# Key, value and query projections in a new order: values first, transposes of finished rows and inputs placed between the projection tiles

## What was changed

The turn now computes the values first. Two transposes stand behind every value tile: the four of the turn's own context behind `v0` and `v1`, and the twelve of the previous turn's rows (`rT`) behind `v2` to `v7`. Queries and keys follow; the four transposes of the next batch's latents stand behind `r8` and `r9`. The power is taken in three parts of 128x32 instead of one of 128x96, the part of the context's keys at the next turn's start. The last 12 row transposes are done behind the loop. Stores of values are in two halves, and queries and keys are stored in separate places. The first turn and the last have orders of their own (no rows of an earlier turn; no later latents). The diff, with removed lines and declarations left out:

```diff
@@ -1078,11 +1078,55 @@
     N = 3 * TT
     W = H2 * D2
     SW = 1024
...
+    PARTS = 3
+    def plan(earlier, ahead):
+        order = []
+        for n in range(KT):
+            order.append(("v", n))
+            if n < 2:
+                order += [("c", 2 * n), ("c", 2 * n + 1)]
+            elif earlier:
+                order += [("rT", 2 * n - 4), ("rT", 2 * n - 3)]
+        for n in range(N):
+            order.append(("r", n))
+            if ahead and n in (2 * TT, 2 * TT + 1):
+                f = 2 * (n - 2 * TT)
+                order += [("l", f), ("l", f + 1)]
+        fills, products, turned = [], 0, 0
+        for what, n in order:
+            if what in "vr":
+                fills.append((f"{what}{n}", products % 4))
+                products += 1
+            else:
+                fills.append((f"{what}{n}", 4 + turned % 4))
+                turned += 1
+        uses = [(what, n) for what, n in order if what in "lcr"]
+        return order, fills, uses
     full, free, start = banks
...
+    opening = [(f"l{f}", 4 + f) for f in range(FT)]
+    closing = [(f"rT{j}", 4 + j % 4) for j in range(N)]
+    order0, fills0, uses0 = plan(False, True)
+    order1, fills1, uses1 = plan(True, True)
+    order2, fills2, uses2 = plan(True, False)
+    before0 = plus(start, fills_of(b for _, b in opening))
+    before1 = plus(before0, fills_of(b for _, b in fills0))
+    before2 = plus(before1, fills_of((B - 2) * [b for _, b in fills1]))
+    looped = plus(before2, fills_of(b for _, b in fills2))
+    def planned(order, fills, uses, before, turn0):
+        bank_of, count, _, _ = plan_banks(fills, before)
+        return order, bank_of, lambda n, i: count(n, i - turn0), uses
+    first = planned(order0, fills0, uses0, before0, 0)
+    steady = planned(order1, fills1, uses1, before1, 1)
+    final = planned(order2, fills2, uses2, before2, B - 1)
+    bank_pre, count_pre, _, _ = plan_banks(opening, start)
+    bank_end, count_end, _, _ = plan_banks(closing, looped)
+    after = plus(looped, fills_of(b for _, b in closing))
...
+            for done in v_stored + [q_stored, k_stored]:
+                sp.sem_inc(done, 1)
+            n = f"l{FT - 1}"
+            sp.wait_ge(full[bank_pre(n)], count_pre(n, 0))
             sp.dma_start(XL[:, :, :], rows(x1_d, 1)).then_inc(x_loaded, 16)
...
+            def store_queries(i):
                 for half in range(2):
                     u = slice(half * D2, (half + 1) * D2)
...
+                    for part, qT in enumerate((qT_h, qT_l)):
+                        sp.dma_start(q_rows(i, half, part), qT[u, :, :].bitcast(F32)).then_inc(q_stored, 16)
+            def store_keys(i):
+                for half in range(2):
+                    u = slice(half * D2, (half + 1) * D2)
+                    for part, kT in enumerate((kT_h, kT_l)):
+                        sp.dma_start(k_rows(i, half, part), kT[u, :, :].bitcast(F32)).then_inc(k_stored, 16)
+            def turn(i, work):
+                order, bank_of, count, _ = work
+                for what, m in order:
+                    n = f"{what}{m}"
+                    if what == "c" and m == FT - 1 and work is not final:
+                        sp.wait_ge(full[bank_of(n)], count(n, i))
+                        sp.dma_start(XC[:, :, :], rows(ctx_d, i + 1)).then_inc(ctx_loaded, 16)
+                    elif what == "v" and m % TT == TT - 1:
+                        sp.wait_ge(free[bank_of(n)], count(n, i) + 1)
+                        half = m // TT
+                        sp.dma_start(v_rows(i, half), V[:, half * TT:(half + 1) * TT, :, :, :]
+                                     .rearrange("p k h s d -> p k (h s d)").bitcast(F32)).then_inc(v_stored[half], 16)
+                    elif what == "rT" and m == FT - 1:
+                        sp.wait_ge(free[bank_of(n)], count(n, i) + 1)
+                        store_queries(i - 1)
+                    elif what == "rT" and m == N - 1:
+                        sp.wait_ge(free[bank_of(n)], count(n, i) + 1)
+                        store_keys(i - 1)
+                    elif what == "l" and m == FT - 1:
+                        sp.wait_ge(full[bank_of(n)], count(n, i))
+                        sp.dma_start(XL[:, :, :], rows(x1_d, (i + 2) % B)).then_inc(x_loaded, 16)
+            turn(0, first)
+            with turns(nc, sp, 1, B - 1) as i:
+                turn(i, steady)
+            turn(B - 1, final)
+            n = f"rT{FT - 1}"
+            sp.wait_ge(free[bank_end(n)], count_end(n, 0) + 1)
+            store_queries(B - 1)
+            n = f"rT{N - 1}"
+            sp.wait_ge(free[bank_end(n)], count_end(n, 0) + 1)
+            store_keys(B - 1)
+            for half in range(2):
+                sp.wait_ge(v_stored[half], 16 * B + 1)
+            sp.wait_ge(q_stored, 16 * 4 * B + 1)
+            sp.wait_ge(k_stored, 16 * 4 * B + 1)
+            sp.wait_ge(x_loaded, 16 * (B + 1))
+            sp.wait_ge(ctx_loaded, 16 * B)
...
+            def low(what, f, i, at):
+                hi, lo = (lT_h, lT_l) if what == "l" else (cT_h, cT_l)
+                pool.wait_ge(th_ready, lows_before(i, what, f) + 1)
+                pool.tensor_tensor(lo[:, f, :], t_f[:, at, :], hi[:, f, :].bitcast(F32), ALU.subtract).then_inc(tl_ready, 1)
+            def invert(part, i):
+                pool.wait_ge(rb_ready, i * PARTS + part + 1)
+                r = rms[:, part * TT:(part + 1) * TT, :].rearrange("p n h -> p (n h)")
+                pool.tensor_tensor(r, r, minus_half[:, :], ALU.pow).then_inc(rms_ready, 1)
             norm["power"](pool, 0)
...
+            for f in range(FT):
+                low("l", f, 0, f % 2)
+            def turn(i, work):
+                order, bank_of, count, _ = work
+                if work is not first:
+                    invert(2, i - 1)
+                for what, m in order:
+                    if what == "c":
+                        low("c", m, i, buffer_of(work, what, m))
+                    elif what == "r" and m == TT:
+                        invert(0, i)
+                    elif what == "r" and m == TT + 1 and work is not final:
+                        norm["power"](pool, i + 1)
+                    elif what == "r" and m == 2 * TT:
+                        invert(1, i)
+                    elif what == "l":
+                        low("l", m, i + 1, buffer_of(work, what, m))
+            turn(0, first)
+            with turns(nc, pool, 1, B - 1) as i:
+                turn(i, steady)
+            turn(B - 1, final)
+            invert(2, B - 1)
...
+            def turn(i, work):
+                order, bank_of, count, uses = work
+                def wait_for_buffer(what, m):
+                    at = uses.index((what, m))
+                    if at >= 2:
+                        kind, n = uses[at - 2]
+                        if kind == "r":
+                            act.wait_ge(ssq_ready, i * N + n + 1)
+                        else:
+                            act.wait_ge(tl_ready, lows_before(i + 1 if kind == "l" else i, kind, n) + 1)
+                    elif work is first:
+                        act.wait_ge(tl_ready, at + 3)
+                    else:
+                        act.wait_ge(ssq_ready, i * N + at - 1)
+                for what, m in order:
+                    n = f"{what}{m}"
+                    b = bank_of(n)
+                    if what == "v":
+                        act.wait_ge(full[b], count(n, i))
+                        if m % TT == 0:
+                            act.wait_ge(v_stored[m // TT], i * 16 + 1)
+                        act.activation(V[:, m, :, 0, :], bank[b][:, :].rearrange("p (h d) -> p h d", h=H2), ACT.Copy)\
+                           .then_inc(vh_ready, 1)
+                    elif what == "r":
+                        act.wait_ge(full[b], count(n, i))
+                        act.activation(R[:, m, :], bank[b][:, :], ACT.Copy).then_inc(free[b], 1)
+                        act.wait_ge(free[b], count(n, i) + 1)
+                        wait_for_buffer(what, m)
+                        act.activation(sq[:, buffer_of(work, what, m), :], R[:, m, :], ACT.Square).then_inc(sq_ready, 1)
+                    elif what == "rT":
+                        turned_high(m, b, count(n, i), i - 1)
+                    else:
+                        wait_for_buffer(what, m)
+                        weigh(what, m, b, count(n, i), buffer_of(work, what, m))
+            turn(0, first)
+            with turns(nc, act, 1, B - 1) as i:
+                turn(i, steady)
+            turn(B - 1, final)
+            for j in range(N):
+                n = f"rT{j}"
+                turned_high(j, bank_end(n), count_end(n, 0), B - 1)
...
+            def mean_square(part, i):
+                dve.wait_ge(ssq_ready, i * N + (part + 1) * TT)
+                p = slice(part * TT, (part + 1) * TT)
```

(195 more changed lines are left out.)

52 lines of the change are left out of this document (5 added, 47 removed).

## The program it belongs to

```python
def _L0_xattn_ref(x, latents, mask, ln_x_g, ln_x_b, ln_l_g, ln_l_b, q_gamma, k_gamma, W_q, W_kv, W_out, b_out):
    def rmsnorm(x, gamma):
        n = jnp.linalg.norm(x, axis=-1, keepdims=True) * x.shape[-1] ** (-0.5)
        return x / jnp.maximum(n, RMS_EPS) * gamma
    xn = layernorm(x, ln_x_g, ln_x_b)
    ln = layernorm(latents, ln_l_g, ln_l_b)
    q = ln @ W_q
    kv = jnp.concatenate([xn @ W_kv, ln @ W_kv], axis=1)
    k, v = (kv[..., :INNER], kv[..., INNER:])
    q, k, v = (to_heads(q), to_heads(k), to_heads(v))
    qn = rmsnorm(q, q_gamma) * SCALE
    kn = rmsnorm(k, k_gamma)
    ...
```

## The kernel as it stood

| | |
|---|---|
| median of 3 executions | 3536.94 us (3535.9 to 3543.96) |
| profiled execution: time, span | 3541.89 us, 3540.1 us |
| granted TensorE clock, mean of the profiled execution | 0.933 |
| PE busy | 2992.7 us, 85% |
| VectorE, ScalarE, GpSimd busy | 1915.9, 1650.4, 1438.9 us (54, 47, 41%) |
| idle time of GpSimd before the 8 powers (L1229) | 219.7 us |

### Profiler output for the unedited kernel

One profiled execution on the slowest core, in us unless ns is written; L12 is line 12 of the kernel. 1 busy time (PEld: TensorE's weight loads), 2 busy tenths in 40 slices (PEclk: granted clock), 3 DMA queues, 4 the chain that ended last, 5 costly groups with the idle time before them and its releaser, 6 DMA issues. The chain is left out here.

```text
span 3540.1 us, 45614 instructions
## 1 busy us (share of the span) xinstructions
PE 2992.7 (85%) x14160; PEld 2408.6 (68%) x14160; DVE 1915.9 (54%) x3165; ACT 1650.4 (47%) x2895; POOL 1438.9 (41%) x1097
## 2 busy tenths in 40 slices
PE   4888889985699999996788888947988888988983
PEld 3677777774588888885666777735766766766772
DVE  3666666554222222222555655536788788787782
ACT  3666666664311111111334444426666566566561
POOL 1677667665233333331333333330234234234244
PEclk9999999997899999998888999978999999999996
DMA  3333333333201110111156566656444444444441
GB/s 103 79 103 104 94 103 89 92 90 109 86 36 36 36 36 36 36 36 60 37 165 174 164 163 161 164 163 155 128 112 123 120 112 123 117 114 119 117 116 35
DMA packets 217416, 358.11 MB, mean 101 GB/s; under 512 B 27386, under 2 KB 95490, under 8 KB 217363
## 3 DMA queue, kind: packets, MB, share of 16 engines
q1 hardware_dynamic: 217362, 357.45, 36.0%
HBM read 197.97 MB, written 109.07 MB: 87 GB/s over the span
## 5 line engine op out<-in xcount | busy, mean ns | idle before, releaser
L461 POOL TENSOR_TENSOR a_pT_l<-a_pT,a_pT_h 128x512 fp32r<-128x512 f32 (+1 forms) x384 | 419.1, 1122 | 220.8 <-ACT a_pT_h L556 220.8
L1749 ACT ACTIVATE c_pT_h<-c_ps 128x512 fp32r<-128x512 f32 x512 | 304.1, 597 | 250.1 <-PE c_ps L1912 234.8
L1810 DVE TENSOR_TENSOR c_pT_l<-c_ps,c_pT_h 128x512 fp32r<-128x512 f32 x512 | 339.8, 682 | 79.6 <-ACT c_pT_h L1749 78.7
L965 ACT ACTIVATE m_g_f<-m_bank,m_b 128x512 f32<-128x512 f32 x128 | 88.0, 688 | 571.2 <-PE m_bank L134 571.2
L1001 DVE CAST m_g_h<-m_g_f 128x512 fp32r<-128x512 f32 x128 | 70.5, 556 | 514.9 <-ACT m_g_f L965 514.9
L1804 DVE TENSOR_REDUCE c_nmax<-c_ps 128x1 f32<-128x1024 f32 x260 | 315.8, 1215 | 55.9 <-PE c_ps L1905 55.9
L919 POOL TENSOR_TENSOR m_g_l<-m_g_f,m_g_h 128x512 fp32r<-128x512 f32 x128 | 166.0, 1299 | 394.0 <-DVE m_g_h L1001 394.0
L1912 PE MATMUL c_ps<-c_ident,c_pr 128*128 128x128 f32 x2048 | 315.4, 278 | 12.4 <-DVE c_oT L1822 8.9
L1739 ACT ACTIVATE c_pr<-c_ps,c_nmax 128x1024 f32<-128x1024 f32 x260 | 289.8, 1115 | 55.5 <-DVE c_nmax L1804 54.1
L1912 PEld LDWEIGHTS c_ps<-c_ident,c_pr 128*128 128x128 f32 x2048 | 257.8, 143 | 82.6 <-DVE c_oT L1822 10.5
L1921 PE MATMUL c_ps<-c_pT_l,c_VS 128*128 128x512 f32 x512 | 233.1, 455 | 92.9 <-DVE c_pT_l L1810 75.1
(11 more groups left out here) (238 smaller groups left out, 7478.5 us busy)
## 6 DMA issues: line engine op xcount, KB each, us to landing
c_KS<-k_halves SPq DMA_DIRECT2D x67, 512.0 KB
c_VS<-v_halves SPq DMA_DIRECT2D x66, 512.0 KB, 4.8
v_halves<-p_V SPq DMA_DIRECT2D x8, 4096.0 KB, 12.8
c_QS<-q_halves SPq DMA_DIRECT2D x67, 256.0 KB
c_KM<-k_halves SPq DMA_DIRECT2D x67, 256.0 KB
a_QS<-a_q_h SPq DMA_DIRECT2D x256, 64.0 KB, 2.0
a_KS<-a_k_h SPq DMA_DIRECT2D x256, 64.0 KB, 2.0
k_halves<-p_kT_h SPq DMA_DIRECT2D x16, 1024.0 KB, 12.5
```

What stands on the lines that cost most here:

```text
L461: pool.tensor_tensor(pT_l[:, m % 2, piece(j)], pT[:, m % 2, piece(j)], pT_h[:, m % 2, piece(j)].bitcast(F32), ALU.subtract).then_inc(pl_re ...
L1749: act.activation(pT_h[:, (m * KT + k) % RING, :], bank[bank_of(n)], ACT.Copy).then_inc(ph_ready, 1)
L1810: dve.tensor_tensor(pT_l[:, slot, :], bank[bank_of(n)], pT_h[:, slot, :].bitcast(F32), ALU.subtract)\
```

## On the chip

The edit saved 2.9% of the run time.

| | before | after |
|---|---|---|
| median of 4 executions each | 3539.76 us | 3436.56 us (3435.58 to 3439.32) |
| profiled execution: span | 3540.1 us | 3435.7 us |
| granted TensorE clock, mean | 0.933 | 0.939 |

The ratio is 0.9709, 95% interval 0.9693 to 0.9726: 103 us faster.

A forecast was written before the change was run, and what follows sets the result against it. TensorE was taken to bound most of a turn, waiting for its partners in the rest; 3537 - 95 (loop) - 9 (last row transposes) - 9 (stores) = 3424 us, plus 10 for queues, gave 3434 us, range 3412 to 3468.

The forecast's parts named there:

- The mechanism: In the loop: the serial stretch of transposes goes, and 11 us are saved in each of six steady turns.
- its estimate of the turn's end: Low parts of the next latents ready 5.6 us after their last transpose, behind a 5.2 us power; 1.5 to 2 us waiting.
- The length of a steady turn: In the loop: 56 + 9.4 + 3 = 68.4 us a turn, against 79.3 before.
- forecast 62: First turn of the loop: no row transposes, about 62 us, which saves 17.
- forecast 67: Last turn of the loop: no latents, about 67 us, which saves 12.
- The rival: Interleaved transposes pull the clock to 0.79 all turn: 65 us of TensorE work become 83, kernel about 3550; chance of slower 0.04.
- The sum of the loop: Six steady turns, the first and the last together save 95 us in the loop.
- eight of the last twelve row transposes: Behind the loop: eight of twelve don't wait for the last power, so 25 us become about 16.
- the work itself stays: In the turns: TensorE's work is kept; only the serial stretch goes.
- The 9 us from queries leaving earlier: Stores at the end: queries, a third of six MB taking 33 us, leave earlier, which saves about 9 us.
- the 10 us held in reserve: On the total: 10 us added to 3424 for in-order queues that hold one another up.

## Afterwards

### Why the prediction was right, and where its sum was wrong

The forecast was 3434 us, range 3412 to 3468; the median is 3436.56. The mechanism held: work placed between the projection tiles runs under them, and the clock stays up. That the total came within 3 us is in part luck, as errors cancelled. A projection tile below is 128 rows by 512 columns in 12 matmuls, and a group is four transposes of 128x128.

**The main cause.** The kernel is faster because the transposes and what the other engines do with them now run under projection matmuls instead of in a serial stretch at the end of each turn. In the loop TensorE's waits fell from 63.8 to 14.5 us, and its busy time for practically the same work fell from 556.5 to 523.3 us mostly because the granted clock rose from 0.92 to 0.98; together 82.5 of the 104.4 us between the two profiled spans. With the transposes of rows and of the next latents put back into blocks, the values still first and the power still in three parts, the loop took 606.6 us instead of 537.8 (620.3 before the change) and the kernel 3516.15 us. The latents' block costs 47.9 us of the loop and the rows' block 16.6 us when each is put back alone. The 13.7 us that are left of the loop's gain are not split further.

**The condition.** The places alone don't do it. With every transpose left in place and the power of 128x96 in one piece at the start of the next turn, the kernel took 3565.16 us: TensorE waited 16.0 us a turn for rows behind the 15.9 us power, which was both longer and later. The prediction used the shorter power only in its estimate of the turn's end.

**The length of a steady turn** was forecast as 68.4 us: 56 for the tiles, 9.4 for 20 groups of transposes (0.47 each, as measured), 3 for waiting and switching. The six steady turns took 67.3 to 68.7 us, 68.2 in the mean. The wait was placed rightly, at the low parts of the next latents, and with 2.0 to 2.1 us just above the 1.5 to 2 us allowed; a third of the power took 5.4 to 5.8 us, not 5.2. The first turn took 64.2 us (forecast 62), as its first matmuls ran at the low clock; the last took 64.5 us (forecast 67).

**The clock.** The rival was that interleaved transposes hold the granted clock at 0.79, for about 3550 us. It was 0.97 to 1.00 in the steady turns. The fall to the low level belonged to the waits around the transposes and not to the transposes: with the twelve groups of rows in one block and a wait of only 0.43 us in it, the granted clock was 1.00 over the block, and where a wait of 8.5 us was put back ahead of the first value tile, its first matmul took 0.79 us instead of 0.50. This is the way in which the Trainium skill, "TensorE: Matmul & The Clock Gate", section "Part 1: The HAM clock gate", describes it: "the default state is throttled, and activity releases the throttle". The windows here agree: 0.92 with 63.8 us of waiting in the loop, 0.98 with 14.5 us.

**The sum of the loop was wrong.** The prediction set eight old turns of 79.3 us, 634 us, against 539 us for the new ones, and called the 95 us between them the loop's gain. The old side holds the last turn's transposes, the new side ends at the last tile. The same transposes were then counted a second time, as 25 us behind the last tile that become 16. Counted once, loop and tail together come to 634 against 539 + 16, a gain of 79 us and not 104, and with its other terms as they are the forecast would have been about 3459 us. Measured from the first projection matmul to the first store of queries it was 645.4 us before and 552.5 after, 92.9 us less. Most of the difference lies in the old kernel, whose turns were not all 79.3 us long: the first took 84.7 us, three others 80.7, and the last 81.3 to its first store.

**The tail.** The prediction said that eight of the last twelve row transposes don't wait for the last power. TensorE did four (1.91 us) and then waited 10.9 us: their banks are emptied by VectorE, and its program normalizes the last four rows, behind the power, before it takes the first low part. With VectorE taking the first eight low parts ahead of these rows, that wait was 3.7 us, the first store left 7.6 instead of 14.7 us after the last tile, and the next phase began 5.3 us sooner after it; the kernel took 3437.48 us, so no gain shows in its time. For the time up to the first store 16 us were forecast, and it took 14.7: luck, since the step behind it failed. The prediction also said that the work itself stays. Of the old 25.2 us, 6.2 passed before the first row transpose, with input transposes for a batch that doesn't exist, and the new order leaves these out. The 9 us from queries leaving earlier did not come: the keys' stores followed right behind the queries', and from the first store to the next phase it took 31.7 us instead of 33.1.

**What covered the error.** The stages give 82.5 us in the loop, 10.4 up to the first store and 1.4 behind it. Ten more us lie in the last phase, the cross attention, which the change doesn't touch: 1157.4 before and 1147.4 after, with 5024 matmuls in both and 966.8 against 956.9 us of busy time, so a matter of the clock. Variants with the same code there took 1146.5 to 1156.1 us. That the change causes these ten us is not shown; one profile of each kernel can't tell it from the spread. But each of the four executions before lies at least 96.6 us above each of the four after, more than the 94.3 us of the three stages, so the ten us may not all be chance. Against the 3459 us, the longer old turns (11 us), the ten us of the last phase and the 10 us held in reserve for queues that hold one another up brought the time down; the 7.6 us that the stores didn't save brought it up. In the new loop no wait of TensorE showed but the one for the latents' low parts. That all this nearly made up for the double count is luck.

**The remaining wait.** That the power in front of the low parts causes the 2 us at each turn's end is true only in part. With the power moved behind them and their transposes one tile earlier, that wait was gone, but VectorE, held by the same power for 2.65 us, passed it on to the first context transposes: 21.3 us of waits instead of 14.4. TensorE's busy time fell by 6.3 us, as the granted clock in the loop was 0.99, so the loop took 538.2 us instead of 537.8; the kernel took 3445.34 us. Why its median is 9 us above the changed kernel's is open: the phases ahead of the loop and the last one were 4.0 and 3.0 us longer in the profile, and they are the same code.

### What to carry to other kernels

Where the bounding engine hands short pieces of work to slower drains, put one or two of them behind each long piece instead of all in a row: the gain is the waits plus the clock that the waits cost, here 49 us and most of 33 us. Look for the in-order engine whose program puts work for a late result (here the power) ahead of work that is ready, since it decides whether the new order holds; and when adding up stages, end both sides at the same event, and give each stage its own row so that a term isn't counted twice.

### What the runs showed of the hardware

- A wait of 2 us can come with a fall to the low clock and need not: after waits of 2.01 to 2.06 us ahead of a value tile, two of the six steady turns went on at full clock and took 67.3 us, and four ran some eight of their first twelve matmuls at the low level, two of these only from the second or fourth matmul on, and took 68.6 to 68.7 us. With the latents' transposes one tile earlier TensorE waited for up to 2.2 us a steady turn ahead of the first context transposes, and the granted clock there was 1.00. Two turns of the changed kernel, timelines of TensorE:

```profile
1835.59 0.69 PE L132 MATMUL p_bank<-p_wkv_h,p_lT_l 128*128 128x512 f32 x1 [2.05 <-POOL p_lT_l L1303]
1836.08 0.63 PE L133 MATMUL p_bank<-p_wkv_l,p_lT_h 128*128 128x512 f32 x1
...
1839.34 0.40 PE L132 MATMUL p_bank<-p_wkv_h,p_lT_l 128*128 128x512 f32 x1
```

```profile
1904.17 0.50 PE L132 MATMUL p_bank<-p_wkv_h,p_lT_l 128*128 128x512 f32 x1 [2.04 <-POOL p_lT_l L1303]
1904.51 0.39 PE L133 MATMUL p_bank<-p_wkv_l,p_lT_h 128*128 128x512 f32 x1
```

- In the kernel with the power in one piece, a VectorE copy of 128x512 took 0.43 us while GpSimd was in its 15.9 us power, and 1.06 us when it started within a GpSimd subtraction of 1.26 us; this copy and the one before it each ended 0.3 us after the subtraction that they met. The Trainium skill, "SBUF — State Buffer", section "SBUF: two separate sides", says of the port pair of VectorE and GpSimd that, of a GpSimd operation and a VectorE operation that uses both of its ports, whichever starts first gets the pair for the whole instruction. The copies beside the subtractions agree with it; the ones beside the power do not, and there the measurement decides.
- GpSimd's power took 15.7 us for 96 elements to a partition and 5.4 to 5.8 us for 32; over the whole kernel the 24 short powers took 134.3 us against 125.4 for the eight long ones.
